# Layer norm of batch 1 in the tail of a Mamba recurrence, with attention's projections between its first scores

**Profile.** One profiled execution on the slowest core, in us unless ns is written; L12 is line 12 of the kernel. 1 busy time (PEld: TensorE's weight loads), 2 busy tenths in 40 slices (PEclk: granted clock), 3 DMA queues, 4 the chain that ended last, 5 costly groups with the idle time before them and its releaser, 6 DMA issues. The chain is left out here.

```text
span 923.0 us, 10941 instructions
## 1 busy us (share of the span) xinstructions
PE 823.8 (89%) x3234; PEld 506.9 (55%) x3234; DVE 676.3 (73%) x742; ACT 589.2 (64%) x937; POOL 539.8 (58%) x368
## 2 busy tenths in 40 slices
PE   4597999889998898977868899989999999999997
PEld 1343443334443343433334555557888888888886
DVE  3889999998989799899943455646565665565665
ACT  4887779678786878876416456556555554555554
POOL 4788989889898798888846944312212221212220
PEclk8699999979999899998997999999999999999999
DMA  6978795878849688695619600002343443343432
GB/s 149 337 254 312 276 320 211 340 284 271 312 189 366 259 275 307 237 347 196 216 13 157 131 1 1 1 1 76 108 137 100 128 121 108 92 130 98 137 105 77
DMA packets 72470, 165.67 MB, mean 179 GB/s; under 512 B 24194, under 2 KB 25236, under 8 KB 72420
## 3 DMA queue, kind: packets, MB, share of 16 engines
q1 hardware_dynamic: 72436, 165.27, 55.7%
HBM read 162.99 MB, written 2.26 MB: 179 GB/s over the span
## 5 line engine op out<-in xcount | busy, mean ns | idle before, releaser
L477 POOL TENSOR_TENSOR prod<-hidden,c_wide 128x1024 f32<-128x1024 f32 x128 | 300.6, 2360 | 51.6 <-DVE hidden L1025 42.7
L589 PE MATMUL ps_y<-prod,ident 128*128 128x512 f32 x512 | 243.4, 616 | 28.1 <-POOL prod L477 15.0
L1025 DVE TENSOR_TENSOR_SCAN hidden<-decay,ps_d 128x1024 f32<-128x1024 f32 x97 | 221.4, 2282 | 12.6 <-ACT decay L810 3.4
L2061 PE MATMUL ps_conv<-hankel,u_high 128*128 128x512 f32 (+1 forms) x768 | 212.5, 358 | 0.1
L589 PEld LDWEIGHTS ps_y<-prod,ident 128*128 128x128 f32 x512 | 95.3, 194 | 149.0 <-issue 122.6
L2061 PEld LDWEIGHTS ps_conv<-hankel,u_high 128*128 128x128 f32 x768 | 138.5, 189 | 24.7 <-DVE u_t L1924 0.3
L2061 PE MATMUL ps_conv<-hankel,u_low 128*128 128x512 f32 (+1 forms) x384 | 137.2, 357 | 0.0
L1889 POOL CAST block_mix<-even 128x256 fp32r (+1 forms) x32 | 12.7, 398 | 204.6 <-PE sums L1930 204.6
L2178 DVE TENSOR_TENSOR stack<-ps_conv,stack 64x512 fp32r<-64x512 f32 x128 | 88.3, 690 | 60.2 <-ACT stack L2145 57.7
L2178 DVE TENSOR_TENSOR qk<-ps_conv,qk 64x512 fp32r<-64x512 f32 x128 | 88.2, 689 | 48.3 <-ACT qk L2145 45.7
L2145 ACT ACTIVATE stack<-ps_conv 64x512 fp32r<-64x512 f32 x128 | 76.2, 595 | 72.3 <-PE ps_conv L2061 70.4
(11 more groups left out here) (285 smaller groups left out, 1186.7 us busy)
## 6 DMA issues: line engine op xcount, KB each, us to landing
c_wide<-bc_rows SPq DMA_DIRECT2D x128, 512.0 KB, 4.9
b_wide<-bc_rows SPq DMA_DIRECT2D x104, 512.0 KB, 5.8
hankel<-filters SPq DMA_DIRECT2D x32, 1026.0 KB, 5.3
plus<-in_M_phi_plus SPq DMA_DIRECT2D x2, 1024.0 KB, 13.8
minus<-in_M_phi_minus SPq DMA_DIRECT2D x2, 1024.0 KB, 17.4
x_pair<-in_x SPq DMA_DIRECT2D x2, 768.0 KB, 9.2
bc_rows<-mixed_and_low SPq DMA_DIRECT2D x8, 128.0 KB, 5.3
out<-plus SPq DMA_DIRECT2D x8, 128.0 KB, 3.6
```

The lines of the kernel that those rows point to most:

```text
L477: nc.gpsimd.tensor_tensor(prod[k % PAIR][:, :], hidden[k % DEEP][:, :], c_wide[s % BC_DEEP][:, :], ALU.mult).then_inc(prod_ready, 1)
L589: mm = nc.tensor.matmul(out, ident[:, :], halves(prod[k % PAIR])[h], start=False, stop=True, skip_group_check=True)
L1025: nc.vector.tensor_tensor_scan(hidden[k % DEEP][:, order], left[:, order], right[:, order], 0.0, ALU.mult, ALU.add).then_inc(hidden_ready, 1)
L2061: mm = nc.tensor.matmul(out, pairs[q][wp][:, 2 * delta + source, :], rows, start=(delta == 0 and term == 0), stop=(delta == 2 * half + 1 a ...
```

**Old kernel.**

| | before |
|---|---|
| time, median of 3 runs | 919.76 us (916.76 to 920.62) |
| profiled execution, its own time | 924.74 us |
| profiled execution, span | 923.0 us |
| PE busy in the span | 823.8 us, 89% |
| DVE, ACT, POOL busy | 73%, 64%, 58% |
| first instruction of attention on PE | at 474.87 us |
| first instruction of the experts' stage on PE | at 624.93 us |

**Computes.**

```python
x = mamba_both_directions(x)      # 4 images, 64 channels, 32x32; ends in group norm, SiLU and + x
t = to_tokens(x)                  # 4 batches of 1024 tokens, 64 channels
t = t + attention(layer_norm(t))  # one causal head of 64; q, k, v from Wq, Wk, Wv
t = t + experts(layer_norm(t))    # spectral filters, 16 per expert, and 3 taps
x = from_tokens(t)
```

**Modification.** The tail of the recurrence now also turns the rows of batch 1 into tokens (in the bank pair that held dt times x), centers, squares and scales them. This stands on DVE between the last scan and the gating product of the last direction; on ACT between the last drive and the take of the output product. The normed tokens stay in a tensor that outlives the stage. Attention begins with turning them back; queries, keys and values of batch 1 come between the first pieces of scores, and the first four blocks of slot 0 are written out among them. Batch 1's tokens are still turned once more in attention, for the residual, but after its values. SiLU of batch 3 moves on ACT from the prologue into slot 0 after block 7's exponential; the reciprocal root of batch 2 on POOL moves ahead of the fourth expert's weighing.

```diff
+    a.xn = sb("xn", [128, TILES, C])
...
-        cen, sq = (soft[:, j * H:(j + 1) * H].rearrange("p (i c) -> p i c", c=C) for j in range(2))
-        xn = a.late[:, H:2 * H].rearrange("p (i c) -> p i c", c=C)
+        cen, sq = ([t[:, j * H:(j + 1) * H].rearrange("p (i c) -> p i c", c=C) for t in (soft, dt[0])] for j in range(2))
+        xn = [a.late[:, H:2 * H].rearrange("p (i c) -> p i c", c=C), a.xn]
...
+                def rstd(b):
+                    pool.wait_ge(ln_step, TOKEN_NORM * (b + 1))
+                    nc.gpsimd.tensor_tensor(a.small[:, 2, :], a.small[:, 1, :], a.minus_half[:, :],
+                                            ALU.pow).then_inc(ln_rstd, 1)
...
-                                pool.wait_ge(ln_step, TOKEN_NORM)
-                                nc.gpsimd.tensor_tensor(a.small[:, 2, :], a.small[:, 1, :], a.minus_half[:, :],
-                                                        ALU.pow).then_inc(ln_rstd, 1)
+                                rstd(0)
...
                 batch(B - 1, last=True)
+                rstd(1)
...
+                def turn_x1(b, out):
+                    for t in range(TILES):
+                        delta, parity = divmod(t, 2)
+                        mm = nc.tensor.transpose(out[:, t * C:(t + 1) * C],
+                                                 x1[:, b * L + SPAN * delta + parity:b * L + SPAN * (delta + 1):2], ident[0:C, 0:C])
+                    mm.then_inc(tok_psum, 1)
+
                 def tokens():
                     pe.wait_ge(g.squared_ready, B - 1)
                     scanned(2 * B - 1, LAST_SHARE[0])
-                    for t in range(TILES):
-                        delta, parity = divmod(t, 2)
-                        mm = nc.tensor.transpose(ps_w[:, t * C:(t + 1) * C],
-                                                 x1[:, SPAN * delta + parity:SPAN * (delta + 1):2], ident[0:C, 0:C])
-                    mm.then_inc(tok_psum, 1)
+                    turn_x1(0, ps_w)
+
+                def next_tokens():
+
+                    scanned(2 * B - 1, N - 1)
+                    turn_x1(1, ps_x)
...
                     if k == 2 * N - Y_LAG:
                         values()
+                    if k == 2 * N - 2:
+                        next_tokens()
                 out_product(B - 1)
...
-                def square():
-                    act.wait_ge(ln_step, 2)
-                    nc.scalar.activation(sq, cen, ACT.Square).then_inc(ln_sq, 1)
-
-                def norm_x():
-                    act.wait_ge(ln_rstd, 1)
+                def square(b):
+                    act.wait_ge(ln_step, TOKEN_NORM * b + 2)
+                    nc.scalar.activation(sq[b], cen[b], ACT.Square).then_inc(ln_step, 1)
+
+                def norm_x(b):
+                    act.wait_ge(ln_rstd, b + 1)
                     for t in range(TILES):
-                        part = nc.scalar.activation(xn[:, t, :], cen[:, t, :], ACT.Copy, scale=a.small[:, 2, t:t + 1])
+                        part = nc.scalar.activation(xn[b][:, t, :], cen[b][:, t, :], ACT.Copy, scale=a.small[:, 2, t:t + 1])
...
                 batch(B - 1, last=True)
+                square(1)
+                norm_x(1)
                 norm_take(B - 1)
...
+                def center_next():
+                    dve.wait_ge(tok_psum, 2)
+                    center_x(1, ps_x[:, 0:H].rearrange("p (i c) -> p i c", c=C))
...
                 u = 2 * B - 1
+                take_values()
+                center_next()
+                spread_x(1)
                 gate_of(u, 1, B)
-                take_values()
...
-                rstd(1)
                 filter_rows(nc, pool, e)
                 norm_rstd(nc, pool, g, a.minus_half, B - 1)
+                weigh_and_sum(nc, pool, e, 0, 3)
+                rstd(2)
+                weigh_and_sum(nc, pool, e, 3, EXPERTS + 2)
                 pool.wait_ge(g.act_ready, B)
                 nc.gpsimd.tensor_tensor(x1[:, (B - 1) * L:], g.mixed[:, :], x1[:, (B - 1) * L:], ALU.add).then_inc(g.x1_ready, 1)
-                weigh_and_sum(nc, pool, e, 0, EXPERTS + 2)
-                rstd(2)
                 weigh_and_sum(nc, pool, e, EXPERTS + 2, 2 * EXPERTS)
...
-                def slot(b):
+                def slot(b, begun=0):
 
                     ahead, after = b + 1 < B, b + 2 < B
-                    for n in range(BLOCKS_T):
...
-                        if after and n == 3:
+                        if after and n == (3 if b else 4):
                             tokens(b + 2)
...
-                tokens(1)
+                normed(1)
                 scores(0, 0, 4)
                 pe.wait_ge(zeroed, 1)
                 maxima(0, 0, rows=0, back=0)
+                queries(1)
                 scores(0, 4, 6)
                 maxima(0, 1, rows=1, back=0)
                 scores(0, 6, 8)
-                normed(1)
+                keys(1)
+                scores_t(0, 0)
+                scores_t(0, 1)
                 scores(0, 8, 10)
                 maxima(0, 2, rows=2, back=0)
+                values(1)
+                attend(0, 0)
+                scores_t(0, 2)
                 scores(0, 10, 12)
-                queries(1)
-                scores_t(0, 0)
-                scores_t(0, 1)
-                keys(1)
+                attend(0, 1)
+                scores_t(0, 3)
                 maxima(0, 3, rows=3, back=0)
-                for b in range(B):
+                attend(0, 2)
+                tokens(1)
+                scores_t(0, 4)
+                attend(0, 3)
+                scores_t(0, 5)
+                slot(0, begun=4)
+                for b in range(1, B):
                     slot(b)
...
-                        take_k(b + 1)
-                    row(b, SPANS - 1)
-                    for n in range(BLOCKS_T):
+                        exp(b, 0)
+                        if ahead:
+                            take_k(b + 1)
+                        row(b, SPANS - 1)
+                    for n in range(0 if b else 4, BLOCKS_T):
...
+                        if b == 0 and n == 6:
+                            norm_silu(nc, act, g, B - 1)
+                            nc.scalar.preload_act_table_set("natural_log_exp_and_others")
...
-                norm_squares(nc, act, g, B - 1, xn_t[:, :], g.mixed[:, :])
-                take_tokens(1)
-                square(1)
-                row(0, 0)
-                row(0, 1)
-                norm_x(1)
+                            keep_row(b + 2)
+
+                norm_squares(nc, act, g, B - 1, k_low[1][0:C, :], g.mixed[:, :])
                 take_normed(1, 0)
                 take_normed(1, 1)
-                norm_silu(nc, act, g, B - 1)
-                nc.scalar.preload_act_table_set("natural_log_exp_and_others")
+                row(0, 0)
+                take_q(1)
+                row(0, 1)
+                take_k(1)
+                exp(0, 0)
+                exp(0, 1)
                 row(0, 2)
-                take_q(1)
+                keep_row(1)
+                exp(0, 2)
+                row(0, 3)
+                exp(0, 3)
+                keep_low(1)
+                take_tokens(1)
+                exp(0, 4)
                 for b in range(B):
                     slot(b)
...
-                    if ahead:
+                    if ahead and b:
                         split_k(b + 1)
                     if b:
                         output(b - 1, 2)
                         output(b - 1, 3)
-                    if ahead:
+                    if ahead and b:
                         take_values(b + 1)
...
-                center_x(1)
-                reduce(0, 4, 6)
-                spread_x(1)
-                reduce(0, 6, 8)
+                split_q(1)
+                reduce(0, 4, 8)
                 maximum(0, 2)
+                split_k(1)
+                reduce(0, 8, 12)
+                maximum(0, 3)
+                take_values(1)
                 norm_stats(nc, dve, g, B - 1)
-                reduce(0, 8, 10)
                 norm_scale(nc, dve, g, B - 1)
-                reduce(0, 10, 12)
-                maximum(0, 3)
-                split_q(1)
                 for b in range(B):
                     slot(b)
```

More of the change, by code:

```diff
@@ L190, in norm_silu @@
                          bias=g.gn[:, 5:6]).then_inc(g.act_ready, 1)
-TOKEN_NORM = 4
+TOKEN_NORM = 5
 def mamba_stage(nc, ins, a, g, e, x1):
@@ L264, in mamba_stage @@
             out_ready a_log_ready one_plus_ready minus_one_ready dt_summed share_ready share_decay skip_ready minus_ready z_kept sum_step
-            dtx_turned dtx_t_ready drive_t_ready drive_turned tok_psum tok_ready ln_step ln_sq ln_rstd xn_ready
+            dtx_turned dtx_t_ready drive_t_ready drive_turned tok_psum tok_ready ln_step ln_rstd xn_ready
             xnt_psum xnt_ready q_psum q_high_ready q_ready k_psum k_high_ready k_ready v_psum v_ready"""
@@ L272, in mamba_stage @@
          dtx_turned, dtx_t_ready, drive_t_ready, drive_turned,
```

(62 more changed lines are left out.)

**Outcome.** Run time stayed within half a per cent, down by 0.49%.

The changed kernel takes 0.9951 of the time before, with a 95% interval of 0.9929 to 0.9974: 916.16 us median (909.21 to 917.76, 12 runs) against 918.84 us (916.21 to 920.68, 12 runs). The ratio is 4.5 us of 918.84. The medians differ by only 2.7 us. The times after fall into two groups, four executions at 909.2 to 910.8 us and eight at 915.6 to 917.8 us, and the median lies in the upper one.

What follows compares the result with a forecast made beforehand. PE was taken to set attention's pace, within a chain of dependences with no engine near full. The terms +0.5 - 8 - 2.5 + 2.5 = -7.5 us gave 912.3 us, range 906.5 to 917.5 us.

Steps and rivals of the forecast that it cites:

- The tail: End of the recurrence: batch 1's layer norm nearly fills DVE's 4.50 us gap; gating product and attention's start 0.5 us later.
- The prologue: Start of attention: with projections between independent scores, 8 us of 10 to 11 us in gaps and half-clock loss come back.
- the half-clock time would come back: PE at granted clock 0.50 in early attention: 3 to 4 us lost, counted among the 10 to 11 us largely recovered.
- Batch 2's wait: PE's 3.68 us wait in attention for batch 2's layer norm shrinks by about 2.5 us with POOL's root moved.
- SiLU among the exponentials: Batch 3's SiLU, over 3.6 us of ACT, ahead of batch 2's normed rows in attention: new stall of about 2.5 us.
- The rest: The rest of attention and the experts' stage: move forward unchanged, with no term in the sum.

**Why the prediction was right in its range, and where its sum was off.**

The forecast was 912.3 us, faster; measured were 916.16 us in the median and a ratio of 0.9951, which is 4.5 us where 7.5 us were forecast. That lies in the stated range, but the gain is 0.49%, just under the 0.5% that was given a chance of 0.79 of being exceeded. The mechanism was right, and it is the main cause of the measured outcome: **PE reaches the second layer norm of the pipeline (batch 2's) 7.1 us earlier, 41.7 us behind attention's first matmul instead of 48.8 us, since batch 1's normed rows are ready when attention begins and batch 2's reciprocal root no longer stands behind six weighings on POOL.** Both are needed. With all of the change but the root's move the kernel was slower than before, 1.0044 (1.0017 to 1.0071), as PE waited 8.70 us for batch 2's normed rows. With the root's move alone it took 1.0004 (0.9978 to 1.003). The reordering of projections and first blocks, a large part of the diff, isn't needed: with the old order put back the ratio was 0.9954 against 0.9951.

Term by term:

- **The tail, forecast at +0.5 us, took +1.6 us in the trace.** The mis-sized part is the clock. In the kernel after, a sum of states on PE took 3.53 us at a lowered clock (0.74 over 460 to 465 us), where the usual length is 1.98 us, and the transposes of batch 1's tokens stood behind it; DVE waited 2.50 us for them and came late to the gated product. Four more traces of the new tail have the same, 8.19 to 8.44 us from last scan to gated product. The one execution of it at full clock took 6.83 us, and the old tail 6.78 us, so there the layer norm in DVE's gap is all but free. The old tail didn't feel such a fall: in the run with the root moved alone the clock was 0.66 over 460 to 465 us, and last scan to gated product still took 6.79 us.
- **The prologue, forecast at -8 us, gave -5.8 us** (attention's first matmul to block 7's transposed scores, 35.50 to 29.70 us, with the same matmuls in it). The forecast counted about 7 us of waits and 3 to 4 us of half-clock loss and expected 8 of them back. The waits were 6.31 us and fell to 2.44 us: those for the layer norm went, but a new one of 1.97 us came, because DVE had to split the queries before it reduced the next scores and so freed their banks late. With two reductions moved ahead of the split that was worth 1.1 us. The step that failed is that the half-clock time would come back: the profile after has a fall of the clock at 482 to 490 us again, and all three traces with this prologue and the early root have it (two of the kernel after, one with two matmuls added in the tail; 29.7 us each). One execution with the same instructions on PE up to there and no fall, in the kernel with the late root, took 26.5 us. So the fall still costs 3.2 us. Before, it cost about 3.7 us by an estimate from the kernel with the old order put back, whose prologue ran at full clock: without its waits that took 28.20 - 2.66 = 25.5 us, and the old one 35.50 - 6.31 = 29.2 us. At full clock the prologue would have given 35.5 - 26.5 = 9.0 us, more than the 8.
- **Batch 2's wait, forecast at -2.5 us, gave -1.3 us.** The wait of 3.68 us vanished, but the forecast missed that another one of 1.94 us came ahead of it, since batch 2's tokens now come a block later and DVE centers them before it reduces the next scores.
- **SiLU among the exponentials, forecast at +2.5 us, cost nothing that shows.** ACT was held for 3.8 us, near the forecast's 3.6 us. What the forecast overlooked is that PE still had scores, two row maxima and the products of the block before to do until 512.34 us, and the next exponential started at 511.79 us. This is read from traces alone; no run moved SiLU by itself. In two variants, with the reductions moved and with the two matmuls added, PE waited 0.31 us for ACT's normed rows a little later.
- The rest moved forward nearly unchanged, as forecast: from batch 2's normed rows to the experts' first matmul 101.8 us against 101.2 us, and 298.0 us in the experts' stage against 298.1 us.

Sum in the traces: 1.6 - 5.8 - 1.3 + 0.5 = -5.0 us. That the forecast of -7.5 us came so near is partly luck, as its errors cancel in part. The tail, the prologue and batch 2's wait were 1.1, 2.2 and 1.2 us less good than forecast and the rest 0.5 us, while a stall of 2.5 us did not come.

Two things stay open. The root alone took 3.4 us of waiting off PE without a measurable gain; part went to a prologue that was 1.2 us longer, and the rest lies within the interval or in executions that no trace shows. And what sets off the fall of the clock isn't found. PE's 2.41 us of idle time in the tail isn't needed for it: with 1.7 us of it filled by two more matmuls the prologue still took 29.71 us. The 1.97 us wait in the prologue isn't enough for it: with the late root a wait of 1.96 us stood there and the clock stayed up. But it may take part. In the five traces in which the new tail ran at a lowered clock (0.66 to 0.74 over 460 to 465 us) another fall came at the end of one of PE's two waits of 1.9 to 2.0 us for DVE or within 2 us behind it, the second one where the first had been closed. In the one trace whose tail ran at full clock both waits stood and neither was followed by a fall. In the kernel before, a fall followed a wait of 2.40 us behind a tail at full clock. No run separates these.

The Trainium skill, TensorE: Matmul & The Clock Gate, in its part on the clock gate, says that the clock follows how busy the engine has been recently and that the count of slow matmuls varies between runs of one kernel. The timed executions fit the second, with mean granted clocks from 0.958 to 0.975 for the kernel after; its two traces, 29.70 and 29.66 us in the prologue, don't show such a difference. That the clock follows recent activity the traces don't contradict, but the two gaps tried here did not decide it.

**What to carry to other kernels.**

When one chain is shortened, look for the next thing that the waiting engine needs and ask which in-order stream makes it and behind what: here one small instruction on POOL, stuck behind 21.6 us of weighing, turned the whole change into a loss (ratio 1.0044) when it was left in its old place. The Trainium skill, Trainium Architecture — The Big Picture, in the section Inside one NeuronCore, puts the general form: each engine has its own instruction stream and they meet only through semaphores; the 8.70 us wait is such a case. A long function on ACT may stand where its consumer has queued work of the same length, as SiLU's 3.8 us did in the trace after. Time lost at half clock should not be counted as gained just because the waits ahead of it go. And where two kernels do their work in a different order, stretches are compared between marks with the same work ahead of them: up to batch 2's tokens, which moved by one block, the prologue's 5.8 us would have read as 4.1 us.

**What the runs showed of the hardware that was not expected.**

The time of one unchanged kernel follows TensorE's mean granted clock from execution to execution: after the change, the four executions at a mean clock of 0.968 or more took 909.2 to 910.8 us and the eight at 0.966 or less 915.6 to 917.8 us. In twelve more executions of it the groups were less clean, with one of 915.2 us at 0.970. A fall to the lower clock moves between executions and small edits: the traces have it at 482 to 490 us (the kernel after, also with two matmuls added in the tail), at 501 to 510 us (two of DVE's reductions moved ahead of the queries' split, and the old order of projections and first blocks) or at 515 to 525 us (batch 2's root put back, in and behind the 8.70 us wait). Profiles of two kernels with the same instructions on PE in a stretch differed by 3.2 us there, so a term of 3 us can't be read from one pair of profiles.
